# The same loads in smaller pieces at other places, tile 0's second products one step earlier, the last tile's scale chain on VectorE, and two sums of magnitudes swapped

## The chip, the cores and the metric

One core of one Trainium2 chip. The metric is the device time of one execution in microseconds (us), as the median of several runs. Lower is better.

## The reference, cut to what matters

The input x has 2 x 2048 rows of 512. Three layers follow each other: a feed-forward layer, an attention-like layer, and the same feed-forward layer again.

```python
def bitlinear(x, w):
    xn = layer_norm(x)                       # absmax_quant: the identity up to its clip
    x_hat = xn + (absmax_quant(xn) - xn)
    w_hat = ternarize_weights(w)             # sign(round(w / mean|w|)) * mean|w|
    return x_hat @ w_hat.T
def ffn(x):
    return bitlinear(gelu(bitlinear(x, w_fc)), w_proj)   # 512 -> 2048 -> 512
x = x + 0.5 * ffn(layernorm(x))
x = x + attn(layernorm(x))    # qkv = x @ W + b; q / |q|, k / |k| over the rows; qn * sum(kn * v)
x = x + 0.5 * ffn(layernorm(x))
```

## The kernel before, in words

All rows stay in SBUF in a buffer X of 32 blocks of 128 rows. Four blocks make a tile of 512 rows. The feed-forward layer runs over 16 tiles: tiles 0 to 7 are the first layer, tiles 8 to 15 the last one. A tile has 16 steps, and each engine has its own hand-written program, step by step: the order on an engine is the order in the code, and semaphores are all that ties the engines together.

Each step has a first product (rows by `w_fc`, 512 columns of a quarter of the hidden width) and a second product (hidden by `w_proj`). In tile 0 the first products are plain: `fc0`, 8 matmuls each. From tile 1 on `fc` computes two blocks of rows by two of columns with seven smaller products of 4 matmuls instead of eight (sums of blocks are made by VectorE: `seed_c12`, `make_c22`, `sum_rows`). ScalarE takes the gelu of a step's result with a sum (`gelu`), writes its high half in 16 bits (`high`), and sums its squares (`square`). VectorE makes the low half (`hidden`, L1116). SyncE (SP) turns both with one transposing DMA (`turn_g`, L340), and TensorE's second product `proj` (L623) follows LAG = 6 steps behind the first one.

The normalised rows of the next tile reach TensorE in the same way: VectorE takes statistics of X (`stats_F`, L1022), GpSimd (POOL) turns them into a scale and a bias (`rows_F`), VectorE scales the rows and sums them, and SP turns them in three pieces into xT (`turn_x`, L323). A tile has two such sets: the rows of its second half are turned at steps 2, 4 and 5 and needed at step 8; those of the next tile's first half are turned at 11, 12 and 13.

When all gelus of half a tile are there, POOL's `post` turns the sums into a scale and a bias of the second product's result: 15 small instructions, each waiting for the one before. VectorE's `post_product` and `post_row` need them (at step 5 for the second half of the tile before). After the last tile `post_last` does the same.

POOL also issues the loads. X's blocks double as a place for the weights before they are quantised, so x can be loaded only when a weight there has been used. `load_x(t)` loads two blocks, 512 KB, in one DMA; `load_WT(c)` loads two blocks of the attention's weights in one DMA of 512 KB, `load_row` one of 256 KB. In tile 1 POOL issues all four `load_WT` and two `load_x` behind `post(1)`; in tiles 2 to 5 two `load_x` behind `post(2n - 1)`, and in tile 5 two `load_row` more.

At the start the weights land one after the other. Sums of magnitudes over each quarter of `w_proj` (`abs_sum_p`) give the threshold at which it is made ternary: ScalarE sums quarters 0, 1 and 2, VectorE quarter 3. ScalarE and VectorE then share the ternary conversions, in tile 0's steps (`first`).

## Time and profile before

| what | us |
|---|---|
| median of 3 runs | 1065.78 (1064.25 to 1065.87) |
| profiled execution, device time | 1065.69 |
| its span in the profile | 1063.9 |
| TensorE (PE) busy | 1028.5 (97%) |
| VectorE (DVE) busy | 775.1 (73%) |
| ScalarE (ACT) busy | 748.2 (70%) |
| GpSimd (POOL) busy | 431.3 (41%) |
| mean granted clock of TensorE | 0.993 of full |

The span reaches from the first to the last instruction; the device time has 1.8 us more around it. A row of a timeline gives the start, the length, the engine, the source line and the operation, how many instructions are merged in it, and in brackets how long the engine had been idle before it and what ended that. TensorE's matmuls are pipelined and the ends of its rows are modelled, so the distance between two starts says more than a row's length.

### The profile page before, as it was taken

What the parts mean: (1) busy time and instruction counts of PE and PEld (TensorE: products, weight loads), DVE (VectorE), ACT (ScalarE), POOL (GpSimd) and SP (SyncE); (2) the same over time, 40 slices, a digit from 0 to 9 for tenths busy, and PEclk for the clock granted to TensorE, in tenths of its full rate; (3) what the DMA queues carried; (4) which work ended last, traced back from release to release, by engine and by line L of the source; (5) the groups of instructions that cost most, each with busy time, mean ns of one, the idle gap of its engine ahead of it and who ended that gap; (6) DMA issues with size and microseconds to landing.
All of it is one profiled execution on the core that took longest, in us unless ns stands there. A gap on an engine that the chain in (4) does not pass through costs nothing.

```text
span 1063.9 us, 16810 instructions
## 1 busy us (share of the span) xinstructions
PE 1028.5 (97%) x5204; PEld 485.1 (46%) x5204; DVE 775.1 (73%) x1359; ACT 748.2 (70%) x1637; POOL 431.3 (41%) x1124
## 2 busy tenths in 40 slices
PE   2998999999999999999999999999999999999997
PEld 1443454545454455454544544455444444444443
DVE  7988578787868667878778686668776767766544
ACT  6875768686868646778587585566777868766874
POOL 0538436363736436314354143434322334332311
PEclk9999999999999999999999999999999999999999
DMA  9577647588756646566647495865676776756754
GB/s 352 115 151 191 116 87 153 88 154 157 160 96 147 116 105 140 99 95 120 114 82 122 91 167 114 159 135 101 123 145 129 138 133 133 134 110 115 139 119 109
DMA packets 437001, 139.80 MB, mean 131 GB/s; under 512 B 425904, under 2 KB 425904, under 8 KB 436400
## 3 DMA queue, kind: packets, MB, share of 16 engines
q1 hardware_dynamic: 430848, 123.00, 60.5%
q0 software_dynamic: 4512, 15.73, 5.3%
q8 instruction: 41, 0.67, 0.3%
q14 instruction: 48, 0.39, 0.1%
q10 hardware_dynamic: 1552, 0.01, 0.1%
HBM read 25.17 MB, written 8.39 MB: 32 GB/s over the span
## 4 chain that ended last, share of the span: by engine, by line
PE 84%; DVE 6%; POOL 3%; issue 3%; DMA 2%; ACT 2%; SPq 0%; ACTq 0%; POOLq 0%; DVEq 0%
PE A L623 34%; PE H L572 17%; PE HY L572 9%; PE S L659 8%; PE HG L572 4%; PE S L640 3%; PE SQ L734 2%; DMA xT<-scratch 2%; PE H L564 2%; PE SQ L640 1%; PE SQ L746 1%; DVE scratch L1116 1%; DVE SB L1422 1%; DVE wf L1424 1%; PE SQ L742 1%
## 5 line engine op out<-in xcount | busy, mean ns | idle before, releaser
L623 PE MATMUL A<-wp,scratch 128*128 128x512 fp8e4 x1984 | 468.8, 380 | 0.2
L623 PEld LDWEIGHTS A<-wp,scratch 128*128 128x128 f16 x1984 | 193.8, 98 | 236.0 <-issue 1.9
L1116 DVE SCALAR_TENSOR_TENSOR scratch<-scratch,kap 128x512 f16<-128x512 f32 x256 | 191.2, 747 | 123.3 <-ACT scratch L870 122.1
L572 PE MATMUL H<-wf,xT 128*128 128x512 fp8e4 x960 | 228.6, 380 | 8.7 <-DMA xT<-scratch 6.4
L870 ACT ACTIVATE scratch<-scratch,kap 128x512 f16<-128x512 f32 x256 | 184.8, 722 | 8.6 <-DMA scratch<-scratch 0.4
L877 ACT ACTIVATE scratch<-scratch 128x512 fp8e4<-128x512 f32 x256 | 157.5, 615 | 0.0
L572 PEld LDWEIGHTS H<-wf,xT 128*128 128x128 f16 x960 | 92.7, 98 | 118.9 <-issue 8.3
L462 POOL TENSOR_TENSOR g_half<-g_tot 128x8 f32<-128x8 f32 x32 | 7.7, 242 | 318.3 <-ACT scratch L877 318.3
L572 PE MATMUL HY<-wf,xT 128*128 128x512 fp8e4 x480 | 124.1, 382 | 0.0
L862 ACT ACTIVATE scratch<-scratch,hscale 128x512 f32<-128x512 f32 x60 | 43.3, 721 | 99.8 <-DVE scratch L1110 99.7
L862 ACT ACTIVATE scratch<-HY,hscale 128x512 f32<-128x512 f32 x60 | 41.0, 683 | 83.0 <-PE HY L572 83.0
L659 PE MATMUL S<-U,qT 128*128 128x512 f16 x384 | 88.1, 379 | 0.3 <-DVE SB L1550 0.3
L862 ACT ACTIVATE scratch<-H,hscale 128x512 f32<-128x512 f32 x76 | 51.6, 679 | 45.4 <-PE H L572 41.3
L1096 DVE TENSOR_TENSOR scratch<-scratch 128x512 f16<-128x512 f32 (+1 forms) x90 | 69.7, 774 | 9.1 <-ACT scratch L838 9.1
L1110 DVE TENSOR_TENSOR scratch<-H,E 128x512 f32<-128x512 f32 x60 | 41.4, 689 | 42.9 <-PE H L572 41.6
L572 PEld LDWEIGHTS HY<-wf,xT 128*128 128x128 f16 x480 | 47.0, 98 | 55.5 <-issue 1.1
L862 ACT ACTIVATE scratch<-HG,hscale 128x512 f32<-128x512 f32 x60 | 41.1, 684 | 39.6 <-PE HG L572 39.6
L838 ACT ACTIVATE scratch<-scratch 128x512 f16<-128x512 f32 (+1 forms) x90 | 61.7, 685 | 0.0
L572 PE MATMUL HG<-wf,xT 128*128 128x512 fp8e4 x240 | 61.6, 379 | 0.0
L659 PEld LDWEIGHTS S<-U,qT 128*128 128x128 f16 x384 | 37.4, 98 | 45.9 <-issue 0.7
L1124 DVE SCALAR_TENSOR_TENSOR X<-A,cP,X 128x512 f32<-128x512 f32 x60 | 44.7, 746 | 14.8 <-POOL nmc L474 11.9
L426 POOL TENSOR_TENSOR pA<-stA 128x2 f32<-128x2 f32 (+1 forms) x15 | 7.1, 471 | 115.2 <-DVE stA L1022 115.2
(250 smaller groups left out, 1470.7 us busy)
## 6 DMA issues: line engine op xcount, KB each, us to landing
out<-X SPq DMA_DIRECT2D x32, 256.0 KB, 2.5
X<-x POOLq DMA_DIRECT2D x14, 512.0 KB, 5.1
X<-wfT SPq DMA_DIRECT2D x4, 1024.0 KB, 10.2
scratch<-scratch SPq DMA_TRANSPOSE x256, 3.2
qT<-WT POOLq DMA_DIRECT2D x12, 256.0 KB, 3.2
Gacc<-WT POOLq DMA_DIRECT2D x12, 256.0 KB, 3.6
X<-wpT SPq DMA_DIRECT2D x2, 1024.0 KB, 16.4
scratch<-wpT SPq DMA_DIRECT2D x2, 1024.0 KB, 16.7
```

The costliest lines, as they stand in the source:

```text
L572: last = nc.tensor.matmul(dst[:], xT_block(G // 2, rows, h, c), wf[:, G % 2, block, c, :], start=start and c == 0 and h == 0, stop=False, ...
L623: last = nc.tensor.matmul(A_of(u)[:], GT[:, Q % T_RING, 4 * h + f, :], wp[:, 4 * j + f, :], start=(first and f == 0 and h == 0), stop=(las ...
L640: last = nc.tensor.matmul(g[:, 0:w], hlA[:, l, s, m * P:(m + 1) * P], hlA[:, r, s, m * P:m * P + w], start=(s == 0 and i == 0), stop=(s == ...
L659: last = nc.tensor.matmul(S0[:], qT[:, DC * l + c, s * P:(s + 1) * P], U[:, 0, r, c, :], start=(c == 0 and i == 0), stop=(c == DC - 1 and ...
L838: nc.scalar.activation(hl_part(i, 0), fv[:, at:at + w], ACT.Copy).then_inc(ln_hi["F"], 1)
L862: nc.scalar.activation(gf[:, Q % G_RING, :], src, ACT.Gelu, scale=hscale[:, 0:1], accum_out=g_sum[:, n % 2, i, j:j + 1]).then_inc(gelu_don ...
L870: nc.scalar.activation(GP[:, Q % P_RING, 0:D], gf[:, Q % G_RING, :], ACT.Copy, scale=kap[:, 0:1]).then_inc(hi_done, 1)
L877: nc.scalar.activation(dump, gf[:, Q % G_RING, :], ACT.Square, saturate=False, accum_out=g_sq[:, n % 2, i, j:j + 1]).then_inc(sq_done, 1)
L1096: V.tensor_tensor(hl_part(i, 1), fv[:, at:at + w], hl_part(i, 0), ALU.subtract).then_inc(ln_lo["F"], 1)
L1110: V.tensor_tensor(gf[:, Q % G_RING, :], H[G % 2][:], E5[:], ALU.add).then_inc(c22_made, 1)
L1116: V.scalar_tensor_tensor(g[:, D:2 * D], gf[:, Q % G_RING, :], kap[:, 0:1], g[:, 0:D], ALU.mult, ALU.subtract).then_inc(lo_done, 1)
L1124: V.scalar_tensor_tensor(X[:, row, :], A_of(SUB * n + i)[:], cP[:, i:i + 1], X[:, row, :], ALU.mult, ALU.add).then_inc(a_read, 1)
```

## The change

There are four parts.

**Loads.** `load_x` and `load_WT` issue DMAs of one block (256 KB) each, and the semaphores count by half a tile (`s_x`, 16 of them) and by pair of blocks (`s_WT`, 4). Behind `post(2n - 1)` POOL issues one `load_x` (the second half of the next tile) in tiles 1 to 6; the other one (the first half of the tile after that) goes behind `post(2n)`. Of the eight blocks of WT, three are issued in tile 1 behind `rows_A`, two at its end, three in tile 2 behind `rows_A`. Tile 5's and 9's first two `load_row` go behind `rows_A` too. VectorE's `column_max` of tile 2 moves from steps 1, 3, 9, 13 to 1, 3, 13, 14, and the small chain behind it from step 14 to 15.

**Second products of tile 0.** They run five steps behind the first ones instead of six; tile 1's step 0 has none. From tile 1's step 1 on the order is as before.

**Sums of magnitudes.** VectorE sums quarter 2 ahead of its ternary conversion of `w_fc`'s second quarter; ScalarE sums quarter 3 at step 0.

**Last chain.** The last `post`, of 15 instructions on POOL, becomes `scale_last`: 12 on VectorE and a power on POOL, between the last `hidden` and `post_last`.

```diff
--- before.py
+++ after.py
@@ -212,10 +212,10 @@
         s_x0 = [sem(f"x0_loaded{i}") for i in range(SUB)]
-        s_x = [sem(f"x_loaded{t}") for t in range(NT)]
+        s_x = [sem(f"x_loaded{t}") for t in range(2 * NT)]
         s_wf = [sem(f"wf_loaded{c}") for c in range(DC)]
         s_wp = [sem(f"wp_loaded{c}") for c in range(4)]
-        s_WT, s_b = sem("WT_loaded"), sem("b_loaded")
+        s_WT, s_b = [sem(f"WT_loaded{k}") for k in range(DC)], sem("b_loaded")
         s_qw = [sem("quad_rows_loaded0"), sem("quad_rows_loaded1")]
         out_stored = sem("out_stored")
         const_ready = sem("const_ready")
@@ -267,6 +267,8 @@
         gu_ready, qd, red_chain, s_pow, s_diag, s_row, s_saved = (
             sem(n) for n in ("gu_ready", "quad_term", "red_chain", "s_pow", "s_diag", "s_row", "s_saved"))
+        last_step, last_var, last_pow, last_ready = (
+            sem(n) for n in ("last_pair_chain", "last_pair_variance", "last_pair_pow", "last_pair_ready"))
         thr_p, sc_chain, sc_one = sem("thr_p"), sem("sc_chain"), sem("sc_one")
         QN = 4 * DC
@@ -402,7 +404,8 @@
             def load_x(t):
-                pool.dma_start(X[:, 2 * t:2 * t + 2, :], x_v[:, 2 * t:2 * t + 2, :]).then_inc(s_x[t // 2], 16)
+                for r in (2 * t, 2 * t + 1):
+                    pool.dma_start(X[:, r, :], x_v[:, r, :]).then_inc(s_x[t], 16)
             steps = [0]
@@ -476,7 +479,7 @@
             def load_WT(c):
                 if c == 0:
                     pool.wait_ge(tern_f, 7)
-                pool.dma_start(WT_st[:, 2 * c:2 * c + 2, :], WT_v[:, 2 * c:2 * c + 2, :]).then_inc(s_WT, 16)
+                pool.dma_start(WT_st[:, c, :], WT_v[:, c, :]).then_inc(s_WT[c // 2], 16)
             def ln_pow_F(k):
                 rsqrt(pw[:], ve[:], ln_pre["F"], ln_pow["F"], k)
@@ -494,27 +497,28 @@
                     load_row(o, 0, 0, 10)
                     load_row(o, 1, 1, 12)
                 post(2 * n - 1)
-                if n == 1:
-                    for c in range(4):
-                        load_WT(c)
-                if n < NT - 2:
-                    if n == NT - 4:
-                        pool.wait_ge(u_lo, 8)
-                    load_x(2 * (n + 2))
-                    load_x(2 * (n + 2) + 1)
-                if r == 0:
-                    pool.wait_ge(g_lo, DC * (o + 1))
-                    load_row(o, 0, DC, 0)
-                    load_row(o, 1, 2 * DC, 0)
+                if n < NT - 1:
+                    load_x(2 * (n + 1) + 1)
                 if r == STEPS:
                     load_row(o, 0, 2, 13)
                 if nxt:
                     rows_F(2 * n + 1)
                 if gram:
                     rows_A(n - 1, 0 if n == 1 else 2, SUB)
+                if n in (1, 2):
+                    for c in range(3) if n == 1 else range(5, 8):
+                        load_WT(c)
+                if r == 0:
+                    pool.wait_ge(g_lo, DC * (o + 1))
+                    load_row(o, 0, DC, 0)
+                    load_row(o, 1, 2 * DC, 0)
                 if r == STEPS:
                     load_row(o, 1, 3, 14)
                 post(2 * n)
+                if n < NT - 2:
+                    if n == NT - 4:
+                        pool.wait_ge(u_lo, 8)
+                    load_x(2 * (n + 2))
                 if r == 0:
                     load_row(o, 0, DC + 1, 2)
                     load_row(o, 1, 2 * DC + 1, 3)
@@ -522,6 +526,9 @@
                     rsqrt(ip[:], prod[:], red_chain, s_pow, o, RC)
                 if nxt:
                     rows_F(2 * n + 2)
+                if n == 1:
+                    load_WT(3)
+                    load_WT(4)
                 if r == 0:
                     load_row(o, 0, DC + 2, 5)
                     load_row(o, 1, 2 * DC + 2, 6)
@@ -543,13 +550,13 @@
             rows_F(2)
             pool.wait_ge(tern_p, 2)
             load_x(4)
-            load_x(5)
             pool.wait_ge(tern_p, 4)
             nc.gpsimd.memset(hlA[:, 0, :, D:D + 2], 1.0).then_inc(one_set, 1)
             nc.gpsimd.memset(hlA[:, 1, :, D:D + 2], 0.0).then_inc(one_set, 1)
             for n in range(1, 2 * NT):
                 tile(n, n <= NT, n < 2 * NT - 1)
-            post(4 * NT - 1)
+            pool.wait_ge(last_var, 1)
+            tt(pP[:, 4, 2:4], pP[:, 2, 2:4], half[:, 0:2], ALU.pow).then_inc(last_pow, 1)
         @block.tensor
@@ -666,11 +673,12 @@
                         hooks(s)
                     if n == 0:
                         fc0(s)
-                        if s >= LAG:
-                            proj(0, s - LAG)
+                        if s >= LAG - 1:
+                            proj(0, s - LAG + 1)
                     else:
                         fc(STEPS * (n - 1) + s)
-                        proj(*divmod(STEPS * n + s - LAG, STEPS))
+                        if n > 1 or s > 0:
+                            proj(*divmod(STEPS * n + s - LAG, STEPS))
                     if with_q and s in Q_AT:
                         q_product(n, Q_AT.index(s))
                     if with_gram:
@@ -984,7 +992,7 @@
             def first(b):
                 if b == 0:
-                    abs_sum_p(2)
+                    abs_sum_p(3)
                 if b in (6, 8, 10):
                     sign((6, 8, 10).index(b))
@@ -1131,11 +1139,39 @@
                 V.scalar_tensor_tensor(X[:, row, :], Tsum[:], nmc[:, i:i + 1], X[:, row, :],
                                        ALU.mult, ALU.add).then_inc(x_sub, 1)
+            def scale_last(n):
+
+                steps = [0]
+
+                def step(ins):
+                    steps[0] += 1
+                    ins.then_inc(last_step, 1)
+                    dve.wait_ge(last_step, steps[0])
+
+                mine = slice(2, 4)
+                m, v, d, z, p = (pP[:, i, mine] for i in range(5))
+                dve.wait_ge(gelu_done, STEPS * (n + 1))
+                dve.wait_ge(sq_done, STEPS * (n + 1))
+                dve.wait_ge(post_ready, 2 * n + 1)
+                step(V.tensor_reduce(tots[:], g_tot[:, :, n % 2, mine, :], AX.X, ALU.add))
+                step(V.tensor_scalar(m, tots[:, 0], -1.0 / F, None, ALU.mult))
+                step(V.tensor_tensor(d, m, m, ALU.mult))
+                step(V.scalar_tensor_tensor(v, tots[:, 1], 1.0 / F, d, ALU.mult, ALU.subtract))
+                V.tensor_scalar(d, v, 0.0, EPS_BIT, ALU.max, ALU.add).then_inc(last_var, 1)
+                step(V.tensor_scalar(z, v, 0.0, 3e38, ALU.is_equal, ALU.mult))
+                step(V.tensor_tensor(z, z, z, ALU.mult))
+                step(V.tensor_tensor(z, z, z, ALU.subtract))
+                step(V.tensor_scalar(m, m, kap[:, 0:1], None, ALU.mult))
+                dve.wait_ge(last_pow, 1)
+                step(V.tensor_tensor(p, p, z, ALU.add))
+                step(V.tensor_scalar(cP[:, mine], p, cs[:, 0:1], None, ALU.mult))
+                V.tensor_tensor(nmc[:, mine], m, cP[:, mine], ALU.mult).then_inc(last_ready, 1)
+
             def post_last(n, i):
                 row = SUB * (n % NT) + i
                 u = SUB * n + i
-                dve.wait_ge(post_ready, 2 * n + i // 2 + 1)
+                dve.wait_ge(last_ready, 1)
                 V.scalar_tensor_tensor(X[:, row, :], Tsum[:], nmc[:, i:i + 1], X[:, row, :],
                                        ALU.mult, ALU.add).then_inc(x_pre, 1)
                 dve.wait_ge(x_pre, i - 1)
@@ -1302,7 +1338,7 @@
                 if with_q:
                     dve.wait_ge(q_saved, SUB * (n - (NT - 1)) + 2 * (p + 1))
                 elif n < NT:
-                    dve.wait_ge(s_x[t], 32)
+                    dve.wait_ge(s_x[2 * t + p], 32)
                 for i in (2 * p, 2 * p + 1):
                     ln_stats("F", n + 1, i, SUB * t + i)
@@ -1475,18 +1511,17 @@
             dve.wait_ge(scal, 3)
             V.reciprocal(kap[:], kinv[:]).then_inc(scal, 1)
             V.tensor_scalar(cs[:], gam[:, 0:1], 0.5 * MEAN / 64, None, ALU.mult).then_inc(scal, 1)
-            ternary_f(D, D)
-            dve.wait_ge(scal, 5)
-
             def abs_sum_p(c):
                 dve.wait_ge(s_wp[c], 16)
                 V.tensor_reduce(absum[:, 1, c:c + 1], wp_st[1][:, 4 * (c - 2):4 * (c - 2) + 4, :], AX.XY, ALU.add,
                                 apply_absolute_value=True).then_inc(abs_dve, 1)
+            abs_sum_p(2)
+            ternary_f(D, D)
+            dve.wait_ge(scal, 5)
+
             def first(b):
-                if b == 0:
-                    abs_sum_p(3)
                 if b == 3:
                     ternary_f(2 * D, D)
                 if b == 7:
@@ -1512,16 +1547,16 @@
                     V.tensor_copy(Tsum[:], HG[:]).then_inc(tsum_saved, 1)
             def column_max(k):
-                dve.wait_ge(s_WT, 16 * 4)
+                dve.wait_ge(s_WT[k], 32)
                 r = slice(2 * k, 2 * k + 2)
                 V.tensor_reduce(acol[:, r], WT_st[:, r, :], AX.X, ALU.max, apply_absolute_value=True
                                 ).then_inc(u_chain, 1)
             def column_scale(b):
-                if b in (1, 3, 9, 13):
-                    column_max((1, 3, 9, 13).index(b))
-                if b == 14:
+                if b in (1, 3, 13, 14):
+                    column_max((1, 3, 13, 14).index(b))
+                if b == 15:
                     dve.wait_ge(s_b, 16)
                     V.tensor_reduce(babs[:], bcol[:, 0:8].rearrange("p (c a) -> p c a", a=1), AX.X, ALU.max,
                                     apply_absolute_value=True).then_inc(u_chain, 1)
@@ -1561,6 +1596,7 @@
             make_c22(GROUPS - 1)
             for s in range(STEPS - DELAY, STEPS):
                 hidden(2 * NT - 1, s)
+            scale_last(2 * NT - 1)
             post_last(2 * NT - 1, 2)
             post_last(2 * NT - 1, 3)
```

## Rows read from the trace of the kernel before

**Rows 1.** The page, part 1: busy time and share of the span

```profile
PE 1028.5 (97%) x5204; PEld 485.1 (46%) x5204; DVE 775.1 (73%) x1359; ACT 748.2 (70%) x1637; POOL 431.3 (41%) x1124
```

**Rows 2.** Timeline of TensorE: rows behind an idle time

```profile
37.24 1.89 PE L564 MATMUL H<-wf,qT 128*128 128x512 fp8e4 x8 [0.18 <-issue]
...
55.87 1.90 PE L564 MATMUL H<-wf,qT 128*128 128x512 fp8e4 x8 [1.21 <-ACT scratch L862]
...
106.39 1.86 PE L572 MATMUL H<-wf,xT 128*128 128x512 fp8e4 x4 [5.06 <-DMA xT<-scratch]
...
228.37 1.02 PE L572 MATMUL H<-wf,xT 128*128 128x512 fp8e4 x4 [2.22 <-ACT scratch L862]
...
347.62 1.02 PE L572 MATMUL H<-wf,xT 128*128 128x512 fp8e4 x4 [1.30 <-DMA xT<-scratch]
```

**Rows 3.** Windows: PE, PEld, DVE, ACT, POOL busy, granted clock, DMA share, GB/s

```profile
106.39:112.08 5.69, 5.69 (x17) 2.07 (x18) 1.00 (x2) 1.80 (x4) 0.54 (x2) 0.60 0.77 147
```

**Rows 4.** Chain that ended last; DMA issues with time to landing, all and 220.49's

```profile
94.09 12.16 DMA xT<-scratch
...
340.51 6.97 DMA xT<-scratch
...
xT<-scratch SPq DMA_TRANSPOSE x90, 3.3
...
xT<-scratch SPq DMA_TRANSPOSE x1, 7.7
```

**Rows 5.** Timeline of POOL: the loads of tile 1

```profile
91.68 2.98 POOL L479 DMA_DIRECT2D X<-WT  x4
94.65 1.44 POOL L405 DMA_DIRECT2D X<-x  x2
```

**Rows 6.** POOL's queue in 85:115, 217.5:228.3, 619.4:627.5: packets, MB, share of 16 engines

```profile
q0 software_dynamic: 864, 3.15, 33.0%
...
q0 software_dynamic: 288, 1.05, 38.0%
...
q0 software_dynamic: 160, 0.52, 41.6%
```

**Rows 7.** Landing of the load issued at 5.80; timelines of VectorE and POOL

```profile
scratch<-wpT SPq DMA_DIRECT2D x1, 1024.0 KB, 19.6
...
34.98 2.35 DVE L1424 SCALAR_TENSOR_TENSOR wp<-X,theta,SB 128x2048 fp8e4<-128x2048 f32 x1
...
91.80 0.74 DVE L1124 SCALAR_TENSOR_TENSOR X<-S,cP,X 128x512 f32<-128x512 f32 x1
...
99.19 0.69 DVE L1104 TENSOR_TENSOR HG<-H,E 128x512 f32<-128x512 f32 x1
...
91.46 0.19 POOL L474 TENSOR_TENSOR nmc<-pP,cP 128x2 f32<-128x2 f32 x1
```

**Rows 8.** Timelines of TensorE, POOL and VectorE at the end of the kernel

```profile
1049.58 8.91 PE L623 MATMUL A<-wp,scratch 128*128 128x512 fp8e4 x40
...
1053.44 0.20 POOL L462 TENSOR_TENSOR g_half<-g_tot 128x8 f32<-128x8 f32 x1 [18.36 <-ACT scratch L877]
...
1058.45 0.75 DVE L1139 SCALAR_TENSOR_TENSOR X<-Tsum,nmc,X 128x512 f32<-128x512 f32 x1 [4.98 <-POOL nmc L474]
...
1060.68 0.75 DVE L1143 SCALAR_TENSOR_TENSOR X<-A,cP,X 128x512 f32<-128x512 f32 x1
```

**Rows 9.** Timeline of VectorE at the start: small steps, with POOL's power between

```profile
8.24 0.17 DVE L1037 TENSOR_SCALAR ve<-vtot 128x4 f32<-128x4 f32 x1
...
9.64 0.16 DVE L1044 SCALAR_TENSOR_TENSOR rf<-pw,zz 128x4 f32<-128x4 f32 x1 [0.94 <-POOL pw L401]
9.84 0.16 DVE L1047 SCALAR_TENSOR_TENSOR nbF<-mF,rf 128x4 f32<-128x4 f32 x1
```

**Rows 10.** Timelines of POOL and VectorE in tiles 2 and 3

```profile
185.62 0.19 POOL L474 TENSOR_TENSOR nmc<-pP,cP 128x2 f32<-128x2 f32 x1
...
207.61 1.28 DVE L1022 BATCH_NORM_STATS2 st<-X 128x6 f32<-128x512 f32 x2
```

## The prediction

> **What bounds the kernel now.** I first read the page's busy shares: TensorE works 97% of the span, and no other engine above 73% [rows 1]. The change removes no matmul, so it can only shorten the 35 us in which TensorE is idle, and the stretches in which it runs slowly. So I went through TensorE's timeline for rows with an idle time in brackets. Before its first matmul it waits 15.35 us for the first rows, which the change leaves alone. After that there are five places worth a look: four waits [rows 2] and the end of the kernel [rows 8].
>
> The first wait, 1.21 us before 55.87, ends with a gelu. The other three, 5.06, 2.22 and 1.30 us, come in tiles 1, 3 and 5, always at step 8, where the second half of the tile needs its rows in xT. The chain of waits names the transposing DMA of the third piece in tiles 1 and 5: it took 12.16 and 6.97 us, where the median of all 90 is 3.3 [rows 4]. In tile 3 the row names ScalarE, but the DMA that SP issued at 220.49 took 7.7 us, so it landed at 228.2, just ahead of the matmul at 228.37: I take this wait as the same kind [rows 2, 4]. What is to be seen behind all three is POOL: `post` ends, its loads go out, and at the same moment VectorE, which waited for the same `post`, finishes the rows whose transposing DMA follows 2.4 us later. In tile 1 these loads are six of 512 KB, 3.15 MB [rows 5]. There the engine's clock falls too: in the 5.69 us behind the wait the granted clock is 0.60, between its two levels of 1.2 and 2.4 GHz (mostly at the lower one), after 5 us without a matmul [rows 3].
>
> **Loads, tile 1.** The six loads ahead of the third piece become one `load_x`, two DMAs of 256 KB: 0.52 MB for 3.15. The 3.15 MB took 33.0% of 30 us, 9.9 us of all 16 DMA engines, 3.1 per MB; the cheapest price for 0.52 MB is 1.6 us. The dearest row is tile 9's, where 0.52 MB beside transposing DMAs took 41.6% of 8.1 us, 3.4 us [rows 6]. The third piece goes out at about 94.4 and lands after 3.3 + 1.6 to 3.3 + 3.4 us, at 99.3 to 101.1. TensorE comes to it at 106.39 - 5.06 = 101.33. So the wait of 5.06 goes in both cases, and the low clock with it: 5.69 x (1 - 0.60) = 2.3 us. Together 7.4. If the piece took tile 3's 7.7 us instead, 0.8 us of a wait would stay. The loads that leave this place are late next: three WT blocks behind `rows_A`, where POOL then waits for ScalarE, the rest in tile 2's start and in its second half.
>
> **Loads, tile 3.** The loads shrink from 1.05 to 0.52 MB. 1.05 MB took 38.0% of 10.8 us, 4.1 us [rows 6]; half of that is 2.05, which leaves 0.2 of the wait of 2.22. At tile 9's price the new half costs 3.4, and only 0.7 is saved. Tile 9's transposing traffic was denser, so I stay near the first end: 1.8 us.
>
> **Loads, tile 5.** 1.05 MB of x and 0.52 MB of `load_row` went out here; 0.52 MB is left. By tile 3's price 4.1 us of DMA work leave a landing of 6.97: the wait of 1.30 goes whole. At tile 9's price for what is left, 3.3 + 3.4 = 6.7, it shrinks by 0.3. I take 1.3.
>
> The rule that speaks against this part is in the Trainium skill, "DMA: Bandwidth & Descriptors", section "Rules for kernel authors": to get the most bandwidth, give each DMA 1 MiB or more. By it pieces of 256 KB are the dearer form, and the sum would be that of the second rival. Tile 9's price, 6.5 us per MB, agrees with it; the 3.1 us per MB of tile 1, in pieces of 512 KB, is far below; no row shows x from POOL in pieces of 256 KB.
>
> What hides the moved loads: the first half of tile 4's rows is now issued behind `post(4)`, whose last instruction is at 185.62, and VectorE reads it at 207.61 [rows 10]. With some 5 us to land that is 16 us of cover, and the other tiles have as much or more. Each extra DMA issue takes POOL about 0.6 to 0.7 us, in stretches in which it waits for ScalarE; at nothing. The four blocks of WT for `column_max` at steps 13 and 14 have some 8 us. Moving `column_max` from step 9 frees 1.2 us of a VectorE that is full there, behind which no wait of TensorE above 0.1 us lies: nothing.
>
> **Second products five behind.** TensorE's seventh first product starts at 37.24; the first second product comes after it. Now it comes ahead, and needs the conversion of `w_proj` that ends at 34.98 + 2.35 = 37.33 [rows 2, 7]: TensorE goes on 0.2 us later than before, with the same work in front of it. At 55.87 it finds one more second product (8 matmuls, 1.73 us) in front of the first product that waits for the gelu, so the 1.21 us vanish. TensorE is ahead by 1.0 us. But this is then handed to VectorE. Tile 0's last first product is now behind one more second product: 1.73 - 1.0, about 0.5 to 0.7 us later than before. POOL's two `post` start from its gelu and run as one chain to 91.46 + 0.19 = 91.65; that moves to 92.1 or 92.3. VectorE's step at 91.80 needs it, and from there runs without a gap to `seed_c12` at 99.19, done at 99.88 [rows 7]. The product that needs the seed started at 101.33 - 1.03 = 100.30 before. It can't start before 100.2 plus some 0.1 to 0.2 for the semaphore. So where TensorE would come 1.0 us early, it waits for the seed: a new wait of about 1 us at tile 1's step 8. I put this part at -0.1, with bounds of -0.5 and +1.0.
>
> **The swap.** Quarter 2 lands at 5.80 + 19.6 = 25.4 [rows 7], just as VectorE gets free at 25.3, so the sum of 2.28 us (quarter 3's length) fits ahead of the conversion, which then ends near 31.3; TensorE needs that at 33.1. ScalarE's sum is as long as before and starts at 28.4, when quarter 3 lands (28.3). TensorE's total waits for its own third first product at either order. Nothing; if the landing slips by 1 us, the conversion's slack of 1.8 us still covers it.
>
> **The last chain.** POOL's 15 instructions start at 1053.44 and VectorE starts at 1058.45, 5.0 us later. Now there are seven dependent small steps of VectorE, four ahead of one power on POOL and three behind it. A step takes 0.20 (9.64 to 9.84), the way over POOL's power 1.40 from the start of the instruction ahead of it (8.24 to 9.64) [rows 9]. Four steps lead to it, 0.8; then 1.4 (the four instructions of the zero case run meanwhile, 0.8); three follow, 0.6: 2.8 us, so VectorE could start at 1056.3. Its last addition would follow 1060.68 - 1058.45 = 2.23 later, at 1058.5. It also needs TensorE's last matmul, which ends at 1049.58 + 8.91 = 1058.49: 1058.6 [rows 8]. The gain is 1060.68 - 1058.6 = 2.1 us; what bounds the end next is TensorE. If each step cost 0.4, it would be 0.9.
>
> **Sum.** 7.4 + 1.8 + 1.3 - 0.1 + 2.1 = 12.5. Against the profiled execution: 1065.69 - 12.5 = 1053.2. The median of the runs is 0.1 higher: 1053.3.
>
> **Rivals.**
> - *The lead of the second products is kept* (chance 13%). POOL's chain took 14 us for 30 instructions, some of them above 1 us; if it runs faster, or VectorE had slack in the stretch before the seed, the 1.0 stays. For it: the wait at 55.87 is real. Against: VectorE has no gap from 91.80 to 99.19. 1053.3 - 1.1 = 1052.2.
> - *Half a load is no cheaper than a whole one* (16%). At tile 9's price and with tile 3's landing in tile 1: 0.8 stays in tile 1, tile 3 gives 0.7 for 1.8, tile 5 0.3 for 1.3. That is 2.9 less: 1056.2. Against: 0.52 MB is still less traffic than 1.05. By the Trainium skill's rule on 1 MiB ("DMA: Bandwidth & Descriptors", "Rules for kernel authors") the time would end here.
> - *Rows come late* (2%, slower). With the first half of a tile loaded only behind `post(2n)`, VectorE's statistics wait for it at step 2. It needs the 16 us of cover to be gone: a landing of 22 us or a `post` as much later, then each us more costs TensorE up to five times, in tiles 2 to 6. At 3 us more the loss of 15 outweighs the gain of 12.5: 1068. Nothing of the sort shows; the longest transfer beside six loads took 12.2.
> - *New stalls eat the gain* (2%): within 0.2% of before, as when the WT blocks meet tile 1's transposing DMAs again.
> - The forecast holds 67%.
>
> **Range and chances.** 0.2%, 2.1 us, is about what a measurement of this kernel can tell from no change. The range goes from the first rival less some tenths (a faster POOL, tile 3 quite clean) to the second one: 1051.6 to 1056.3, which leaves out some 13%. Faster 96%, same 2%, slower 2%.
>
> **What would show it.** TensorE's timeline without an idle time above 1 us at step 8 of tiles 1, 3 and 5, a granted clock of 1.00 behind it, and landings of the third piece of 4 to 6 us. No wait near 55.87, a new one of about 1 us ended by VectorE's seed (L1104) in tile 1. VectorE's `post_last` near 1056.3 on the old time scale, its last addition 0.1 us behind TensorE's last matmul. I would be wrong if the third pieces still took 7 us, or if waits for x or WT appear on VectorE.

## The result, and the profile after

The changed kernel takes 1051.88 us as the median of 4 runs (1051.19 to 1052.13), beside 1065.01 for the kernel before on the same chip: 1.3% less, ratio 0.9869, 95% interval 0.9852 to 0.9887. The profiled execution took 1052.00 us, 13.7 less than the one before (1065.69), with a span of 1050.2. So the comparison to be explained is 13.7 us measured against the 12.5 of the sum.

Busy time of the changed kernel, from its page, to be read against [rows 1]:

```profile
PE 1026.0 (98%) x5204; PEld 485.6 (46%) x5204; DVE 776.5 (74%) x1371; ACT 748.0 (71%) x1637; POOL 438.1 (42%) x1128
```

TensorE has the same 5204 matmuls and is busy 2.5 us less: the most of that, 2.3, is the stretch at the lower clock, which is gone. The rest of the gain is idle time. Its timeline, at the places of [rows 2] and around them:

```profile
37.48 1.90 PE L630 MATMUL A<-wp,scratch 128*128 128x512 fp8e4 x8 [0.33 <-DVE wp L1460]
...
56.49 1.89 PE L571 MATMUL H<-wf,qT 128*128 128x512 fp8e4 x8
...
99.75 1.90 PE L579 MATMUL H<-wf,xT 128*128 128x512 fp8e4 x8 [0.56 <-DVE HG L1112]
...
104.08 1.03 PE L579 MATMUL HG<-wf,xT 128*128 128x512 fp8e4 x4
...
218.32 1.02 PE L579 MATMUL H<-wf,xT 128*128 128x512 fp8e4 x4 [0.17 <-DMA xT<-scratch]
```

No wait at 56, a new one of 0.56 us that ends with VectorE's seed (L1112), no wait for tile 1's rows, and 0.17 for 2.22 in tile 3. In tile 5 no wait is left. The landings of the third pieces in tiles 1, 3 and 5 (DMA view, stretches around their issues at 93.96, 212.64 and 329.99), against 12.16, 7.7 and 6.97 in [rows 4]:

```profile
xT<-scratch SPq DMA_TRANSPOSE x1, 4.8
...
xT<-scratch SPq DMA_TRANSPOSE x1, 5.5
...
xT<-scratch SPq DMA_TRANSPOSE x1, 3.9
```

The window behind the place of the old wait, with the columns of [rows 3], shows a granted clock of 1.00, the level of 2.4 GHz, for 0.60:

```profile
104.08:109.77 5.69, 5.69 (x28) 2.62 (x27) 5.24 (x11) 5.53 (x14) 3.27 (x5) 1.00 0.65 161
```

The end of the kernel, timelines of TensorE, POOL and VectorE, against [rows 8]:

```profile
1037.93 8.95 PE L630 MATMUL A<-wp,scratch 128*128 128x512 fp8e4 x40
...
1042.78 0.72 POOL L559 TENSOR_TENSOR pP<-pP,half 128x2 f32<-128x2 f32 x1 [19.34 <-DVE pP L1160]
...
1044.26 0.75 DVE L1175 SCALAR_TENSOR_TENSOR X<-Tsum,nmc,X 128x512 f32<-128x512 f32 x1
...
1046.98 0.75 DVE L1179 SCALAR_TENSOR_TENSOR X<-A,cP,X 128x512 f32<-128x512 f32 x1 [0.47 <-PE A L630]
```

`post_last` now starts 6.33 us behind the last 40 matmuls (before: 8.87), and the last addition waits for TensorE: it starts 9.05 us behind them instead of 11.10.

**Where the 13.7 us came from.** Each figure is a difference of two starts, before and after. The product at whose start [rows 3] ends, 112.08, starts at 104.08: 8.0 us. Of these 0.55 were there at the product that needs the seed (100.30, now 99.75); 7.45 are the wait and the low clock. The 0.55 are on the scale of the span: TensorE's first product of tile 0 came 0.24 later in the changed kernel's execution (21.46 for 21.22), so behind it 0.79 are gained. In the kernel before, 0.25 of that was a stop in front of the second product at 98.56, which waited for a transposing DMA of hidden rows; the rest is the lead (below). From there to tile 3's product (228.37, now 218.32) 2.05 more. From there to the last 40 matmuls (1049.58, now 1037.93) 1.6: the wait of 1.30 and small gaps. The last chain gives 2.05. Sum: 0.55 + 7.45 + 2.05 + 1.6 + 2.05 = 13.7.

### The profile page after: what moved, and what is told of

It is laid out like the page before. It is cut to its first block, busy times and chain, and to the rows that moved or that the text cites. A ratio compares the mean times of both kernels' runs of the same rounds, so it can differ in the third digit from the quotient of the medians.

```text
span 1050.2 us, 16827 instructions
## 1 busy us (share of the span) xinstructions
PE 1026.0 (98%) x5204; PEld 485.6 (46%) x5204; DVE 776.5 (74%) x1371; ACT 748.0 (71%) x1637; POOL 438.1 (42%) x1128
## 4 chain that ended last, share of the span: by engine, by line
PE 89%; DVE 3%; ACT 3%; POOL 2%; issue 2%; DMA 1%; SPq 1%; POOLq 0%; ACTq 0%; DVEq 0%
PE A L630 38%; PE H L579 18%; PE HY L579 9%; PE S L666 8%; PE HG L579 5%; PE S L647 3%; PE SQ L742 2%; PE H L571 2%; PE SQ L647 2%; ACT xT L956 1%; PE SQ L754 1%; DMA xT<-scratch 1%; PE SQ L750 1%; DMA X<-x 0%; ACT qT L986 0%
## 5 line engine op out<-in xcount | busy, mean ns | idle before, releaser
L1118 DVE TENSOR_TENSOR scratch<-H,E 128x512 f32<-128x512 f32 x60 | 41.3, 689 | 43.2 <-PE H L579 41.8
L1209 DVE TENSOR_TENSOR muT<-S,SB 128x512 f32<-128x512 f32 x32 | 22.0, 688 | 42.9 <-PE S L666 42.9
```

Of the source, the lines that this page charges most:

```text
L1118: V.tensor_tensor(gf[:, Q % G_RING, :], H[G % 2][:], E5[:], ALU.add).then_inc(c22_made, 1)
```

## The experiments

Each is the changed kernel with the edit shown. Where times of profiles are compared, they are counted from the first product of tile 0 (21.46 in the changed kernel), since the first rows arrive up to half a us earlier or later from one execution to another; on this scale the last 40 matmuls of the changed kernel come at 1016.47.

### Undoing one part

**The lead.**

```diff
-                        if s >= LAG - 1:
-                            proj(0, s - LAG + 1)
+                        if s >= LAG:
+                            proj(0, s - LAG)
...
-                        if n > 1 or s > 0:
-                            proj(*divmod(STEPS * n + s - LAG, STEPS))
+                        proj(*divmod(STEPS * n + s - LAG, STEPS))
```

> The changed kernel, with tile 0's second products six steps behind again. Theory A (the lead of about 1.1 us is partly kept, because POOL's chain behind the last gelu of tile 0 ended before VectorE needed it by much): the wait of 1.2 us for a gelu near 55.9 returns, tile 1's step 8 starts some 0.5 to 0.7 us later than in the changed kernel (there at 99.75), the time is 0.6 us longer. Rival B (the prediction's: everything is handed to VectorE and the lead even costs): 0.1 us shorter, no wait for the seed in tile 1 in either.

Measured: 1053.4 us (1052.44 to 1054.12), ratio 0.9872 [0.9851, 0.9892]. TensorE's timeline:

```profile
56.07 1.90 PE L571 MATMUL H<-wf,qT 128*128 128x512 fp8e4 x8 [1.38 <-ACT scratch L869]
```

The old wait is back, the one for the seed is gone, and the last 40 matmuls come at 1016.96, 0.49 later. The two ratios differ by 0.0003, or 0.3 us, far less than their intervals, so the size is taken from the profiles. The product that needs the seed starts 78.83 us after the first one here and 78.29 in the changed kernel. That place is steady from one execution to the next: in six other kernels below that keep both the lead and the swap, and change nothing that lies ahead of it on the path (the last chain undone, the loads as before, WT back, x back, x in DMAs of 512 KB, the first pair of block sums shortened) it lies at 78.31 to 78.60, and in the two without the lead at 78.83 and 78.90. The last 40 matmuls are less steady: single waits of 1.3 us in a later tile come and go. The lead gains about 0.4 to 0.5 us, where the prediction had -0.1.

**The swap.**

```diff
-                    abs_sum_p(3)
+                    abs_sum_p(2)
...
-            abs_sum_p(2)
...
+                if b == 0:
+                    abs_sum_p(3)
```

> The changed kernel, with the sums of magnitudes as before (VectorE quarter 3 at step 0, ScalarE quarter 2). Theory A: nothing, within 0.2 us: the total waits for TensorE's own products in either order. Rival B (the swap frees VectorE for the lead): 0.5 us or more longer, with TensorE's second product near 37.5 starting later.

Measured: 1053.0 us (1051.96 to 1053.48), 0.9864 [0.9847, 0.9882]: by the runs alone not told from the changed kernel. The profile tells more. Timelines of TensorE and VectorE, and the landing of the DMA that SP issued at 29.41:

```profile
38.14 1.89 PE L630 MATMUL A<-wp,scratch 128*128 128x512 fp8e4 x8 [1.47 <-DMA scratch<-scratch]
...
28.63 0.74 DVE L1124 SCALAR_TENSOR_TENSOR scratch<-scratch,kap 128x512 f16<-128x512 f32 x1
```

```profile
scratch<-scratch SPq DMA_TRANSPOSE x1, 8.6
```

Without the swap VectorE reaches the first low half at 28.63 (with it at 31.30). SP's first transposing DMA then goes out amid POOL's loads of x and takes 8.6 us; in the changed kernel it goes out at 32.08, behind them, and takes 3.9. The first second product waits 1.47 us for it, and the product that needs the seed comes 1.1 later; the last 40 matmuls come at 1018.26, 1.8 later: 0.3 more are tile 3's wait, 0.43 for 0.17, the rest lies behind it. So the swap carries weight. That it does so by when this DMA is issued, amid the loads or behind them, is read from the timelines and was not tried by itself.

**Both.** The two edits above together.

> The changed kernel with the lead and the swap undone together; the loads and the last chain stay as changed. Theory A: the swap matters only because the earlier second product needs its quarter of w_proj and its turned hidden rows 1.7 us sooner; without the lead there is slack for either order, so this run equals the one with only the lead undone: a wait of about 1.4 us before the first product near 56 that ends with a gelu, no wait near 38, the last 40 matmuls 0.4 to 0.5 us later after the first product than in the changed kernel, 1052.3 to 1053.4 us. Theory B: the order of the sums delays something by itself: a wait near 38 stays or the one near 56 grows to 2 us or more, and the time is 1053.8 to 1055.

Measured: 1052.58 us (1052.0 to 1053.35), 0.9876 [0.9859, 0.9892]. TensorE's timeline:

```profile
56.13 1.90 PE L571 MATMUL H<-wf,qT 128*128 128x512 fp8e4 x8 [1.21 <-ACT scratch L869]
```

No wait near 38; the product that needs the seed comes 78.90 us after the first one, and 78.83 with only the lead undone. Up to there the swap is worth nothing without the lead: theory A. With the lead it covers about 1 us (79.42 without the swap, 78.29 with it): by these profiles the lead costs 0.5 us without the swap (79.42 against 78.90) and gains 0.5 with it. Behind that place theory A's figure missed:

```profile
219.44 1.02 PE L579 MATMUL H<-wf,xT 128*128 128x512 fp8e4 x4 [0.52 <-DMA xT<-scratch]
```

The last 40 matmuls come at 1017.65, 0.7 later than with only the lead undone, with this wait in tile 3 as the largest part. Both kernels without the swap have it (0.43 and 0.52); whether it is the swap's or one execution's is open, and the runs do not show it (1052.58 against 1053.4).

**The last chain.** `post(4 * NT - 1)` on POOL again, no `scale_last`.

> The changed kernel, with the last post on POOL again. Theory A: the last addition starts 11.1 us behind the start of TensorE's last 40 matmuls instead of 9.05, so 2.05 us longer. Rival B (the end is bound by the last transposing DMA or the store): under 1 us longer.

Measured: 1054.32 us (1053.61 to 1055.74), 0.988 [0.9862, 0.9898]. Timelines of TensorE and VectorE:

```profile
1038.19 8.96 PE L629 MATMUL A<-wp,scratch 128*128 128x512 fp8e4 x40
...
1047.06 0.75 DVE L1174 SCALAR_TENSOR_TENSOR X<-Tsum,nmc,X 128x512 f32<-128x512 f32 x1 [4.98 <-POOL nmc L477]
...
1049.29 0.75 DVE L1178 SCALAR_TENSOR_TENSOR X<-A,cP,X 128x512 f32<-128x512 f32 x1
```

The wait of 4.98 us and the 11.10 from last matmuls to last addition are those of the kernel before, so the part is worth 11.10 - 9.05 = 2.05. By the ratios of the runs it is 1.2, by the medians 2.4; the intervals hold all three.

### The loads: place, amount, piece

Five kernels differ only in where and in what pieces POOL's loads go. In the diffs `load_x` and `load_WT` are as in the change (256 KB) unless said. First all loads of x and WT at their old places (their later calls are taken out and the start's `load_x(5)` is back, which the diffs here and below leave out; the two `load_row` of tile 5 stay at their new place):

```diff
                 post(2 * n - 1)
-                if n < NT - 1:
-                    load_x(2 * (n + 1) + 1)
+                if n == 1:
+                    for c in range(8):
+                        load_WT(c)
+                if n < NT - 2:
+                    load_x(2 * (n + 2))
+                    load_x(2 * (n + 2) + 1)
```

> The changed kernel, with its loads in pieces of 256 KB, but all loads of x and WT at their places of before (six times 512 KB behind tile 1's post, two times behind that of tiles 2 to 5); the two load_row of tile 5 stay behind rows_A. Theory A (the bytes at the place count): the waits of 5.1, 2.2 and the low clock in tile 1 return, tile 5's wait shrinks or goes since 0.52 MB less is there: 9 to 10.5 us longer. Rival B (the size of a piece counts): with pieces of 256 KB the transposing DMAs get through between them, less than 4 us longer.

Next the same places with DMAs of 512 KB, as before the change:

> As e4, but in pieces of 512 KB, the very loads of before for x and WT (the two load_row of tile 5 stay behind rows_A). It holds places and bytes and doubles the piece. Theory A (only bytes at the place count, e4's excess has another cause): same as e4 within 1 us, tile 1's third piece lands in 15 us or so. Theory B (a piece of 256 KB is dearer per byte beside transposing DMAs, seen in e4 as 64% of 18.8 us for 3.15 MB against 67% of 14.7 us before): tile 1's wait is back at 5 us and the kernel 3 to 4 us shorter than e4, some 10.5 longer than the changed kernel.

Measured: 1066.09 us (1064.56 to 1073.86), 1.001 [0.9987, 1.0032], with 256 KB; 1063.24 (1061.98 to 1064.59), 0.9972 [0.9959, 0.9985], with 512 KB. For each, tile 1's wait in TensorE's timeline, and the third piece in the chain of waits:

```profile
110.73 1.87 PE L576 MATMUL H<-wf,xT 128*128 128x512 fp8e4 x4 [8.92 <-DMA xT<-scratch]
```

```profile
94.86 15.74 DMA xT<-scratch
```

```profile
105.74 1.86 PE L575 MATMUL H<-wf,xT 128*128 128x512 fp8e4 x4 [4.86 <-DMA xT<-scratch]
```

```profile
94.05 11.55 DMA xT<-scratch
```

The places carry the gain of the loads: the second is 11.4 us above the changed kernel by the medians and 11.0 by the ratios, where the loads' terms above make 11.1. The match is in part luck, since tile 5's wait does not come back here (its two `load_row` stay behind `rows_A`) and tile 3's is 1.48. And at the old places 3.15 MB in pieces of 256 KB hold the transposing DMA 4.2 us longer than in pieces of 512 KB. POOL's queue in 85:115, with 256 and with 512 KB:

```profile
q0 software_dynamic: 960, 3.15, 40.2%
```

```profile
q0 software_dynamic: 864, 3.15, 30.9%
```

That is 3.8 us of all 16 DMA engines per MB for 2.9. The first run came out some 4 us longer than expected: the dearer piece was not in the expectation, nor were a wait of 1.38 at 79.21 and the granted clock of 0.70 behind tile 3's wait of 2.52. Its ten runs fall in two groups, six at 1064.6 to 1066.8 and four at 1070.1 to 1073.9, and the profile is of the second; what parts them was not found. The next kernel shows the dearer piece in a profile near its median.

Now only WT back behind `post(1)`, x spread as changed:

```diff
                 post(2 * n - 1)
+                if n == 1:
+                    for c in range(8):
+                        load_WT(c)
```

> The changed kernel with all eight blocks of WT behind tile 1's post, in pieces of 256 KB; x stays spread. Bytes at that place: 0.52 + 2.10 MB, of 3.15 in e4. Theory A (bytes ahead of the third piece): tile 1's wait returns with 6 to 8 us and the low clock with 2.2, and nothing in tiles 3 and 5: 8 to 10 us longer. Rival (any of the two kinds alone fits in): under 3 us.

Only x back, WT spread as changed:

```diff
-                if n < NT - 1:
-                    load_x(2 * (n + 1) + 1)
+                if n < NT - 2:
+                    load_x(2 * (n + 2))
+                    load_x(2 * (n + 2) + 1)
```

> The changed kernel with only the loads of x at their old places, in pieces of 256 KB: behind post(1) POOL now issues four of them (1.05 MB) ahead of the third piece, the loads of WT stay at their new places. Theory A (the amount of data ahead of the piece sets its landing): tile 1's third piece lands 7 to 8 us after its issue, as tile 3's did in the kernel before, TensorE waits 0.3 to 1.5 us there, and tiles 3 and 5 get waits of 2.2 to 2.6 and about 0.5 to 1.5 us: 3 to 5.5 us slower than the changed kernel, 1055 to 1057.5 us. Theory B (it was WT that made the whole of tile 1's wait, and x from POOL is harmless in any place): landings of 4 to 5.5 us as in the changed kernel, no wait above 0.3 us in tiles 1, 3 and 5, 1051.5 to 1052.5 us.

Measured: 1064.39 us (1062.74 to 1070.77), 0.9989 [0.9972, 1.0007], for WT; 1055.72 (1053.86 to 1057.34), 0.9906 [0.9887, 0.9926], for x. TensorE's timeline and the chain of the first, then timeline, chain and window of the second:

```profile
109.57 1.86 PE L576 MATMUL H<-wf,xT 128*128 128x512 fp8e4 x4 [8.16 <-DMA xT<-scratch]
```

```profile
94.57 14.86 DMA xT<-scratch
```

```profile
220.40 1.87 PE L579 MATMUL H<-wf,xT 128*128 128x512 fp8e4 x4 [2.12 <-DMA xT<-scratch]
```

```profile
212.75 7.51 DMA xT<-scratch
```

```profile
220.40:226.00 5.60, 5.60 (x19) 2.23 (x20) 4.61 (x10) 2.55 (x6) 2.48 (x6) 0.70 1.07 158
```

WT alone makes tile 1's wait and costs most of what all loads cost in the same pieces (12.5 of 14.2 us by the medians, where 8 to 10 were expected). 2.62 MB in pieces of 256 KB hold the third piece for 14.86 us, longer than 3.15 MB in pieces of 512 KB do. x alone, 1.05 MB behind `post(1)`, lets tile 1's third piece land in 6.6 us without a wait there, but it brings back tile 3's: 7.51 us to land, 2.12 of wait, and behind it 5.6 us at a granted clock of 0.70, between its two levels. This profile is of the slowest of four runs (1053.86, 1054.23, 1057.21, 1057.34) and has one more wait, 1.27 us at 667.69, for a transposing DMA of hidden rows. Theory A holds in its order of sizes, with an overlap (1.05 MB: 5.6 us in tile 5, 6.6 and 7.5 in tiles 1 and 3, 7.7 in tile 3 of the kernel before; 0.52 MB: 3.9 to 5.5); tile 5 stayed without a wait, against its figure.

Last, the new places with x in DMAs of 512 KB:

```diff
-                for r in (2 * t, 2 * t + 1):
-                    pool.dma_start(X[:, r, :], x_v[:, r, :]).then_inc(s_x[t], 16)
+                pool.dma_start(X[:, 2 * t:2 * t + 2, :], x_v[:, 2 * t:2 * t + 2, :]).then_inc(s_x[t], 16)
```

> The changed kernel with each load_x as one DMA of 512 KB, at the new places; WT stays in blocks of 256 KB. Theory A: the places had the bytes halved already, no wait of TensorE is left for xT above 0.2 us, so the piece is worth nothing in time: within 0.2 us. Theory B (the piece is dear): the third pieces of tiles 1 to 6 land 0.5 us or more earlier (4.8 and 5.5 us in tiles 1 and 3 now), and the wait of 0.17 in tile 3 goes. Rival (short pieces let the transposing DMAs through): landings of 6 us and more, a wait of 1 us in tile 3.

Measured: 1052.41 us (1051.41 to 1052.86), 0.9869 [0.9853, 0.9886]. Landings 4.6 and 5.5 us in tiles 1 and 3, last 40 matmuls at 1016.48: no difference. At the new places the size of x's pieces does nothing; WT's was not tried there.

### What sets the seed, and what is behind its wait

**The column sums of `w_proj` one product later.** In tile 0's step 15 TensorE issues them (16 matmuls, 3.45 us) behind its second product, ahead of which they kept the last first product waiting.

```diff
                         fc0(s)
                         if s >= LAG - 1:
                             proj(0, s - LAG + 1)
+                        if s == STEPS - 1:
+                            weight_sums()
```

> The changed kernel with TensorE's 16 matmuls for the column sums of w_proj behind the last first product of tile 0 instead of ahead of it. Theory A (the lead of tile 0 ends at VectorE's seed in tile 1 because POOL's two post start from the last gelu, 78.0 now): that gelu comes 3.4 us earlier, POOL's chain ends near 87 instead of 91.6, VectorE loses its wait of 0.77, TensorE its 0.7 before the product of step 8: 0.6 to 0.7 us shorter. Rival (VectorE's own work bounds the seed): less than 0.2 us.

The same with x in DMAs of 512 KB:

> The changed kernel with the column sums of w_proj in tile 0 issued by TensorE behind its second product of step 15 instead of ahead of it, and with x loaded in DMAs of 512 KB at the new places. Theory A: TensorE's last first product of tile 0 and with it POOL's scale and VectorE's seed come about 1 us earlier, the wait of 0.56 us for the seed in tile 1 goes, and the piece of 512 KB costs nothing: 1051.2 to 1051.6 us where the changed kernel has 1051.9. Theory B: the wait moves to another place (a transposing DMA in a later tile, or the seed a group later), and the time stays within 0.3 us of the changed kernel's.

Measured: 1051.86 us (1050.71 to 1053.53), 0.9866 [0.9847, 0.9886], and 1051.99 (1051.75 to 1052.68), 0.9873 [0.9858, 0.9888]: both the same as the changed kernel. In both the wait for the seed is gone, and the product behind it comes 0.5 us earlier (77.8 for 78.3). One part of the expectation failed. Counted from the first product, POOL's chain did start 3.3 us earlier, but it ended only 0.5 us earlier (at 90.57, where 87 was expected), because it took 16.4 us instead of 13.6, in both kernels. Its first two rows and its last one in the first of them:

```profile
74.13 1.51 POOL L465 TENSOR_TENSOR g_half<-g_tot 128x8 f32<-128x8 f32 x1 [7.59 <-ACT scratch L887]
75.72 1.18 POOL L466 TENSOR_TENSOR tots<-g_half 128x4 f32<-128x4 f32 x1
...
90.38 0.19 POOL L477 TENSOR_TENSOR nmc<-pP,cP 128x2 f32<-128x2 f32 x1
```

In the changed kernel the first two take 0.19 and 0.20 us. In the first one's profile, the slowest of its four runs, stand two waits, 1.24 us at 220.07 and 1.30 at 731.17, each for a transposing DMA of hidden rows. The second of them is not the edit's: a wait of 1.30 us at 731.28 also stands in the first run on POOL's chain below, in which tile 1 lies as in the changed kernel. In the profile with 512 KB there are none, and the last 40 matmuls come at 1016.03, 0.44 earlier, too little for the runs to tell. No version is shown to beat the changed kernel.

**POOL's chain.** The two `post` of tile 0 are 30 small instructions in a row. With the lead undone they took 14.2 us, from 77.69 to 91.86, and VectorE's step behind them did not wait; in the changed kernel 13.6, from 77.98 to 91.61, and VectorE's step waited for their end. The chain of the latter, in part, and VectorE beside it:

```profile
81.56 1.01 POOL L422 TENSOR_SCALAR pP<-pP 128x2 f32<-128x2 f32 x1
82.65 1.02 POOL L423 TENSOR_TENSOR pP<-pP 128x2 f32<-128x2 f32 x1
...
89.27 0.19 POOL L423 TENSOR_TENSOR pP<-pP 128x2 f32<-128x2 f32 x1
...
81.27 1.22 DVE L1369 TENSOR_TENSOR wf<-wf 128x1024 fp8e4<-128x1024 fp8e4 x1
...
82.40 1.22 DVE L1370 TENSOR_TENSOR wf<-wf 128x1024 fp8e4<-128x1024 fp8e4 x1
...
91.65 0.75 DVE L1132 SCALAR_TENSOR_TENSOR X<-S,cP,X 128x512 f32<-128x512 f32 x1 [0.77 <-POOL nmc L477]
```

The same line takes 1.02 or 0.19 us; the long ones end just behind a VectorE instruction with two inputs in SBUF (82.57 behind 82.49, 83.67 behind 83.62). Two runs tried whether that is the cause.

> The changed kernel in which VectorE makes the two block sums of the second half of w_fc's quarters, at tile 0's step 14, over 16 columns instead of 512 (the rest of these blocks is zero, set at the start); these two instructions of 1.22 us, each with two inputs in SBUF, lie beside POOL's scale chain of tile 0, in which the instructions at 81.56 and 82.65 take 1.01 and 1.02 us where the same lines take 0.38 and 0.19 in the chain behind. TensorE's matmuls stay as they are, with other values. Theory A (a small POOL instruction waits while VectorE runs one with two inputs in SBUF): the two POOL rows fall to 0.2 to 0.5 us, the 30 instructions of POOL take 12.0 to 12.7 us instead of 13.6, VectorE's seed and with it the product behind it come earlier, the wait of 0.56 us for the seed in tile 1 goes, and the last 40 matmuls come 0.4 to 0.6 us earlier after the first product. Theory B (POOL's long rows are its own or come from something else): both stay near 1.0 us, the chain takes 13.5 us or more and the wait for the seed stays.

This edit shortened another pair than the one meant. Nothing moved beside POOL's chain, its two rows stayed at 1.01 and 1.02 and the wait for the seed at 0.56 (1053.02 us, two runs); it decides between neither theory. The right pair:

```diff
+            V.memset(wf[:, 1, 6:7], 0.0)
...
-                    V.tensor_tensor(w[:, T1], w[:, B12], w[:, B11], ALU.subtract, saturate=False).then_inc(blocks_made, 1)
-                    V.tensor_tensor(w[:, T4], w[:, B21], w[:, T2], ALU.subtract, saturate=False).then_inc(blocks_made, 1)
+                    c = slice(0, D) if q == 0 else slice(0, 16)
+                    V.tensor_tensor(w[:, T1, :, c], w[:, B12, :, c], w[:, B11, :, c], ALU.subtract, saturate=False).then_inc(blocks_made, 1)
+                    V.tensor_tensor(w[:, T4, :, c], w[:, B21, :, c], w[:, T2, :, c], ALU.subtract, saturate=False).then_inc(blocks_made, 1)
```

> The run before shortened the wrong pair: the two VectorE instructions of 1.22 us that lie beside POOL's long rows are the other half of these block sums, made at tile 1's step 1, and those stood unchanged, as did POOL's rows of 1.01 and 1.02 us. Here that pair is made over 16 columns instead of 512, all else as in the changed kernel, TensorE's matmuls with other values. Theory A (a small POOL instruction waits while VectorE runs one with two inputs in SBUF): POOL's two rows fall from 1.01 and 1.02 us to 0.2 to 0.5, its 30 instructions take 12.0 to 12.8 us instead of 13.6, the wait of 0.56 us for the seed in tile 1 goes or falls under 0.1, and the product behind it comes 0.5 us earlier after the first product. Theory B (the long rows are POOL's own or come from something else): both stay near 1.0 us, the chain takes 13.5 us or more and the wait for the seed stays.

Measured: 1052.08 us (two runs). POOL's timeline:

```profile
81.12 0.69 POOL L422 TENSOR_SCALAR pP<-pP 128x2 f32<-128x2 f32 x1
81.89 0.20 POOL L423 TENSOR_TENSOR pP<-pP 128x2 f32<-128x2 f32 x1
```

The second row fell from 1.02 to 0.20, the chain took 12.4 us (77.54 to 89.98), and the wait for the seed went: theory A. The edit also takes 2 us of work from VectorE, but that is not what brought the seed forward: at its step L1118 VectorE waits for TensorE in both kernels, 65.6 us after the first product here (86.46) and 65.7 in the changed kernel (87.15). From there to the step that needs POOL's result it takes 3.66 us here and 4.50 there, of which 0.77 are the wait for POOL. The 0.69 is beside a VectorE instruction that moved there (81.03 to 81.72, two inputs in SBUF). The product behind the seed came 0.8 us earlier, and it was lost later in this profile, to waits of 1.54 us at 220.03 and 0.63 at 663.16 for transposing DMAs of hidden rows. By the Trainium skill, "SBUF — State Buffer", section "Who interferes with whom", a VectorE instruction with two SBUF inputs contends with a GpSimd instruction that reads SBUF; these rows agree.

## Why the prediction was right or wrong

- **Loads, tile 1**: 7.4 predicted, 7.45 measured. The landing of 4.8 us lies just under the 4.9 to 6.7 given, wait and low clock went together.
- **Tile 3**: 1.8 predicted, 2.05 measured. I took some of tile 9's dearer price as likely; the cheap end, 2.05, was the right one.
- **Tile 5**: 1.3 predicted; 1.6 from tile 3 to the end, of which 0.3 are small gaps and no term of mine.
- **Last chain**: 2.1 predicted, 2.05 measured, with TensorE as the new bound, the last addition 0.1 us behind it. `post_last` started 0.4 us earlier than worked out, which costs and gives nothing.
- **The lead: the step that failed**, the term of -0.1 for "Second products five behind". The mechanism was right: no wait at 56, and a new one for the seed. Its size was not: 0.56 us for about 1, so that 0.5 of the lead stayed. Tile 0's last first product did come 0.5 us later, as worked out, and POOL's chain started 0.49 later (77.98 for 77.49). But I then moved the chain's end by as much, to 92.1 or 92.3, as if its 30 durations were fixed. They depend on what VectorE does beside them: the chain took 13.6 us for 14.2, ended at 91.61 for 91.65, and the seed came no later. (Half of the 0.49 is the later first product. Counted from there the chain starts 0.25 later, which is 1.73 for one more second product less 1.47: the stop at 55.87 is 1.37 us by the distance of the starts, more than the 1.21 in the bracket, and 0.10 at 62.89 went with it. The end comes 0.28 earlier.) The kernel with the two VectorE instructions shortened shows that dependence; that it also makes the particular 0.5 us between the two kernels is read from which rows are long in each, and was not tried by itself. The rival "the lead of the second products is kept" named this ("if it runs faster") and got 13%; half of what it said came. That it came at all also needed the swap, to which the prediction gave nothing: without it the lead costs 0.5 us by the profiles.
- **The swap**: "nothing" was right for the kernel without the lead and wrong as a reason. I looked only at when the sums and conversions end, and left out that the order also moves VectorE's first low half, and with it SP's first DMA, into or out of POOL's loads: 8.6 us to land, or 3.9. With the lead it covers about 1 us. The sum does not show this miss: its lead was worked out with the swap in place.
- **Half a load is no cheaper than a whole one**: excluded. 1.05 MB of x at the old places costs 3.8 us by the medians, 0.52 MB no wait above 0.2 us. By the Trainium skill, "DMA: Bandwidth & Descriptors", section "Rules for kernel authors", a DMA wants 1 MiB or more for the most bandwidth. The smaller piece is the dearer one in the runs with 3.15 MB at the old places, 3.8 us per MB for 2.9, and lands the transposing piece 4.2 us later; at the new places the kernel takes the same time with x in 256 KB and in 512 KB.
- Rows that come late and new stalls by WT: nothing of either in the changed kernel's profile.

The errors add up one way: 0.65 up to the seed (0.55 for -0.1: the lead's 0.54, and the 0.25 at 98.56 and the later first product, which cancel), 0.25 for tile 3, 0.3 behind tile 5, 0.05 each way for the rest: 13.7 for 12.5.

## What to carry to other kernels

Loads that nobody waits for can set a kernel's time by what they delay: look for the transfer on the path that goes out just behind them, and first move them to where no such transfer is due; the size of x's pieces did nothing once they were there. When a step is reordered, ask of each engine which DMA now leaves earlier or later, and into what traffic. And a chain of small GpSimd instructions has no length of its own: read it beside VectorE's timeline before you shift it on paper.

## What the runs showed of the hardware that was not expected

- The same GpSimd instruction of 128x2 (L423) takes 0.19 or 0.20 us, and 1.02 us beside a VectorE instruction of 1.22 us with two inputs in SBUF. The chain of 30 took 12.4, 13.6, 14.2 or 16.4 us in four kernels.
- Of 90 transposing DMAs into xT the median takes 3.3 us [rows 4]; behind 3.15 MB of loads one took 11.6 or 12.2 us with pieces of 512 KB and 15.7 with pieces of 256 KB, behind 2.62 MB in pieces of 256 KB 14.9. Why the smaller piece is dearer there was not tried.
- The length of a wait on the row does not decide the clock by itself: after a wait of 2.12 us (x back) the granted clock was 0.70 in the next 5.6 us, after 2.22 us in tile 3 of the kernel before it was 1.00:

```profile
228.37:234.00 5.63, 5.63 (x27) 2.56 (x28) 4.52 (x10) 3.58 (x8) 2.38 (x6) 1.00 1.21 158
```

- Waits for a transposing DMA of hidden rows come and go in single profiles: 1.2 and 1.5 us at 220 in two of the three in which tile 1 is 0.5 to 0.8 us earlier, and 1.3 us near 731 in two kernels, one of which leaves tile 1 as it is. What they collide with was not found.
